# Attention row sums: half of them made by products with ones on TensorE, with their maxima in 512-wide parts

## The diff under test

- An image has 32 blocks of 128 queries and one head (2 halves, 4 heads, 4 blocks). ScalarE made the row sums of all; now it makes those of 16 (kind "a"). They use one PSUM tile, row_ps.
- For the others (kind "p", the first 256 queries of each half) VectorE takes the maximum of 512 keys at a time from part_ps and joins the two parts later. Their row sums are made in sum_ps, by products of a 128 x 32 tile of ones with the first 256 columns of the probabilities, four for each chunk, right after the value products.
- ScalarE copies the value product and these sums from PSUM into norm (evacuate). The sums go through DRAM to a 128 x 8 tile, VectorE inverts them, and they go back through DRAM (gather_sums, spread_inverse). The normalization (finish) stands at place 17 of a half, not at place 1, and reads norm alone.
- The hidden values of the feed-forward part are read out of PSUM by ScalarE, not by VectorE.
- The 3 x 3 convolution goes over the whole image in 9 taps; before it was made of 2 x 9 taps of half an image.
- The tables of places are new, now by number of place from 0 to 63.

```diff
+ACC = UNITS // 2
+EDGE = HALF // 2
 SUM_LAG = 2
 SPLIT_LAG = 2
 UNIT_LEAD = 8
+HID_LAG = 1
+PLACES = HEADS * NT
 def unit_at(place):
-    if place % 2:
+    lead = place + UNIT_LEAD
+    ahead, (g, r) = 1 + lead // PLACES, divmod(lead % PLACES, 4)
+    if r == 3:
         return None
-    lead = place + UNIT_LEAD
-    return (1, lead // 2) if lead < HEADS * NT else (2, (lead - HEADS * NT) // 2)
-CONV_AT = [[14 + 2 * t for t in range(9)], [1 + 2 * t for t in range(9)]]
-DONE_AT = 1
+    return ahead, "a" if r == 1 else "p", g, r // 2
+CONV_AT = [[23, 25, 27, 29, 31], [1, 5, 9, 13]]
+EVACUATE_AT = 3
+P_INVERT_AT = 11
+DONE_AT = 17
 SPLIT_AT, INVERT_AT = 23, 25
-QK_AT = [(0, 0), (1, 1)]
-PROJ_AT = [(2, 2), (3, 0)]
-ROWS_AT, INV_AT = [(6, 1), (14, 1)], [(6, 3), (14, 3)]
-V_AT = [[(12, 2), (12, 2)], [(12, 2), (13, 2)]]
-V_T_AT = [[(13, 0), (13, 2)], [(15, 0), (15, 2)]]
-FC1_AT = [[(7, 1), (7, 2), (9, 0), (9, 2), (11, 3), (12, 0)],
-          [(7, 0), (7, 1), (10, 0), (10, 3), (11, 0), (11, 2)]]
-GELU_AT = [(12, 1), (12, 1)]
-FC2_AT = [[(3, 1), (3, 2), (3, 3)],
-          [(4, 0), (4, 3), (5, 0), (5, 1), (5, 3), (6, 0)],
-          [(7, 3), (8, 0), (8, 3), (9, 0), (9, 2), (9, 3)],
-          [(12, 2), (12, 2), (12, 2), (12, 3), (12, 3), (12, 3)]]
+QK_AT = [0, 5]
+PROJ_AT = [19, 21]
+ROWS_AT, INV_AT = [25, 57], [27, 59]
+V_AT = [[50, 51], [53, 54]]
+V_T_AT = [[53, 61], [56, 61]]
+FC1_AT = [[23, 29, 33, 36, 40, 44],
+          [23, 29, 39, 41, 43, 45]]
+GELU_AT = [49, 49]
+FC2_AT = [[10, 11, 12],
+          [13, 14, 15, 16, 17, 18],
+          [30, 31, 33, 34, 35, 37],
+          [46, 47, 48, 49, 50, 51]]
...
+    part_max = sb(st, "part_max", [P, ACC, 2])
+    row_sum = sb(st, "row_sum", [P, 2, ACC])
+    row_inv = sb(st, "row_inv", [P, ACC])
+    col_sum = sb(st, "col_sum", [P, ACC])
+    col_inv = sb(st, "col_inv", [P, ACC])
+    ones = sb(st, "ones", [P, HD])
...
-    max_ps = [ps(st, f"max_ps{u}", [P, POS]) for u in range(2)]
+    row_ps = ps(st, "row_ps", [P, POS])
+    part_ps = ps(st, "part_ps", [P, HALF])
     pv_ps = ps(st, "pv_ps", [P, HALF])
+    sum_ps = ps(st, "sum_ps", [P, HALF])
...
+    def column(what, g):
+        at = NT // 2 * (g // 2) + g % 2 + (2 if what == "a" else 0)
+        return slice(at, at + 1)
...
             def item(k, u):
+                if not isinstance(k, int) or k > 1:
+                    gather_sums(2 * k - 3, 1)
...
+                if not isinstance(k, int) or k > 1:
+                    spread_inverse(2 * k - 3, 1)
                 if not isinstance(k, int) or k > 0:
                     spread(k - 1, 1 - u, 1)
+                    gather_sums(2 * k - 2, 0)
+                    spread_inverse(2 * k - 2, 0)
                 spread(k, u, 0)
...
-                sp.dma_start(inv_d[hf].rearrange("(a n) -> a n", n=P), inv_t[:]).then_inc(inv_out, 16)
+                sp.dma_start(inv_d[hf, 1].rearrange("h (m n) -> (h m) n", n=P), inv_t[:]).then_inc(inv_out, 16)
+            def gather_sums(half, hf):
+                sp.wait_ge(pv_used, 2 * half + 2)
+                sp.dma_start(col_d[hf], norm[0:P:HD, HALF:HALF + EDGE]).then_inc(col_out, 16)
+                sp.wait_ge(col_out, 16 * half + 16)
+                sp.dma_start(col_sum[:], col_d[hf].rearrange("h (p j) -> (h p) j", j=ACC)).then_inc(col_in, 16)
+            def spread_inverse(half, hf):
+                sp.wait_ge(col_ready, half + 1)
+                sp.dma_start(inv_d[hf, 0].rearrange("h (p j) -> (h p) j", j=ACC), col_inv[:]).then_inc(col_inv_out, 16)
+                sp.wait_ge(col_inv_out, 16 * half + 16)
                 sp.wait_ge(inv_out, 16 * half + 16)
-                wait_from(sp, norm_step, 2 * half - 2)
                 for h in range(HEADS):
-                    sp.dma_start(norm[HD * h:HD * h + HD, at],
-                                 inv_d[hf, HALF * h:HALF * h + HALF].partition_broadcast(HD)).then_inc(norm_in[hf], 16)
+                    sp.dma_start(norm[HD * h:HD * h + HD, HALF:].rearrange("p (t n) -> p t n", t=2),
+                                 inv_d[hf, :, h, :].partition_broadcast(HD)).then_inc(norm_in[hf], 16)
...
+            def evacuate(half):
+                act.wait_ge(pv_done, NT * (half + 1))
+                wait_from(act, norm_step, 2 * half)
+                nc.scalar.activation(norm[:, 0:HALF], pv_ps[:], ACT.Copy).then_inc(pv_used, 1)
+                nc.scalar.activation(norm[:, HALF:HALF + EDGE], sum_ps[:, 0:EDGE], ACT.Copy).then_inc(pv_used, 1)
+            def read_hidden(n, j):
+                t, at = n // 2, slice(HALF * (n % 2), HALF * (n % 2) + HALF)
+                rows = slice(0, ROWS[t])
+                if n % 2 == 0:
+                    act.wait_ge(dft_step, DFT_IMG * fc1_image(j) + DFT_OPS * (t + 1))
+                act.wait_ge(full["fc1"], count("fc1", n, j, 0) + 1)
+                nc.scalar.activation(hid[rows, t, at], bank[rows], ACT.Copy).then_inc(used["fc1"], 1)
             def step(j, q, s, attn, post, prep, ffn):
                 for c in range(CHUNKS):
                     hf, m = divmod(c, NT)
                     for h in range(HEADS):
+                        place = HEADS * m + h
                         if attn:
                             i = HEADS * c + h
                             if h == 0:
                             act.wait_ge(s_full, 64 * j + (i + 1))
                             nc.scalar.activation(prob[c % 2][:, h, :], s_ps[i % 2][:],
                                                  ACT.Exp).then_inc(prob_ready, 1)
-                        ahead, unit = unit_at(HEADS * m + h - SUM_LAG) or (0, 0)
-                        if ahead and (prep if hf + ahead > 1 else attn):
+                        if place == EVACUATE_AT and (attn if hf else post):
+                            evacuate(2 * j + hf - 1)
+                        ahead, what, g, _ = unit_at(place - SUM_LAG) or (0, "", 0, 0)
+                        if what == "a" and (prep if hf + ahead > 1 else attn):
                             half, odd = 2 * j + hf + ahead, (hf + ahead) % 2
-                            if unit == 0:
+                            if g == 0:
                                 wait_from(act, inv_ready, half - 1)
-                            act.wait_ge(max_ready, UNITS * half + (unit + 1))
-                            nc.scalar.activation(max_ps[unit % 2][:], max_ps[unit % 2][:], ACT.Exp,
-                                                 bias=neg_max[:, odd, unit:unit + 1],
-                                                 accum_out=row_sum[:, odd, unit:unit + 1]).then_inc(sum_ready, 1)
-                        if (post if s else ffn) and (c, h) == GELU_AT[s]:
+                            act.wait_ge(max_ready, ACC * half + (g + 1))
+                            nc.scalar.activation(row_ps[:], row_ps[:], ACT.Exp,
+                                                 bias=neg_max[:, odd, column("a", g)],
+                                                 accum_out=row_sum[:, odd, g:g + 1]).then_inc(sum_ready, 1)
+                        if (post if s else ffn) and HEADS * c + h - HID_LAG in FC1_AT[s]:
+                            read_hidden(FC1_AT[s].index(HEADS * c + h - HID_LAG), j)
+                        if (post if s else ffn) and HEADS * c + h == GELU_AT[s]:
                             gelu(q, s)
...
+            def invert_columns(half):
+                dve.wait_ge(col_in, 16 * half + 16)
+                wait_from(dve, col_inv_out, 16 * half)
+                nc.vector.reciprocal(col_inv[:], col_sum[:]).then_inc(col_ready, 1)
             def finish(j, hf):
                 at, half = slice(HALF * hf, HALF * hf + HALF), 2 * j + hf
                 flat = att[:].rearrange("p a b -> p (a b)")
-                dve.wait_ge(pv_done, NT * (half + 1))
+                dve.wait_ge(pv_used, 2 * half + 2)
                 dve.wait_ge(norm_in[hf], 16 * HEADS * (j + 1))
-                nc.vector.tensor_tensor(norm[:, at], pv_ps[:], norm[:, at], ALU.mult).then_inc(norm_step, 1)
+                nc.vector.tensor_tensor(norm[:, 0:HALF], norm[:, 0:HALF], norm[:, HALF:],
+                                        ALU.mult).then_inc(norm_step, 1)
                 dve.wait_ge(norm_step, 2 * half + 1)
-                dve.wait_ge(conv_taps, 9 * half + 9)
-                nc.vector.tensor_tensor(flat[:, at], flat[:, at], norm[:, at], ALU.add).then_inc(norm_step, 1)
-            def maximum(half, odd, unit):
-                dve.wait_ge(max_full, UNITS * half + (unit + 1))
-                nc.vector.tensor_reduce(neg_max[:, odd, unit:unit + 1], max_ps[unit % 2][:], op=ALU.max,
-                                        axis=AX.X, negate=True).then_inc(max_ready, 1)
+                dve.wait_ge(conv_taps, 9 * j + 9)
+                nc.vector.tensor_tensor(flat[:, at], flat[:, at], norm[:, 0:HALF], ALU.add).then_inc(norm_step, 1)
+            def maximum(half, odd, what, g, part):
+                if what == "a":
+                    dve.wait_ge(row_full, ACC * half + (g + 1))
```

(135 more changed lines are left out.)

11 lines of the change are left out of this document (5 added, 6 removed).

## What the kernel has to compute

```python
def attention(x, qkv_w, proj_w, pe_w):          # 4 heads, KEY_DIM 16, HEAD_DIM 32, n = 1024
    qkv = conv1x1(x, qkv_w).reshape(b, NUM_HEADS, 2 * KEY_DIM + HEAD_DIM, n)
    q, k, v = jnp.split(qkv, [KEY_DIM, 2 * KEY_DIM], axis=2)
    attn = jax.nn.softmax(jnp.einsum('bhdn,bhdm->bhnm', q, k) * SCALE, axis=-1)
    out = jnp.einsum('bhdj,bhij->bhdi', v, attn).reshape(b, c, h, w)
    out = out + dwconv3x3(v.reshape(b, c, h, w), pe_w)
    return conv1x1(out, proj_w)

def fmffn(x, fc1_w, fc1_b, cw, fc2_w, fc2_b):   # HID 340, windows of 4 x 4
    t = gelu(einsum('bhwc,oc->bhwo', t, fc1_w) + fc1_b)
    f = rfft2(windows of t) * complex(cw)
    return einsum('bhwo,co->bhwc', irfft2(f), fc2_w) + fc2_b

for i in range(3):
    bf = bf + attention(bf, qkv_w[i], proj_w[i], pe_w[i])
    bf = bf + fmffn(bf, fc1_w[i], fc1_b[i], cw[i], fc2_w[i], fc2_b[i])
```

## The kernel as it stood

| | |
|---|---|
| time, median of 3 runs | 5023.74 us (5019.97 to 5028.73) |
| span of the profiled execution | 5026.6 us |
| busy over the span | TensorE 4178.9, VectorE 3832.9, ScalarE 3731.6, GpSimd 2365.2 us |
| busy in 700 us of the layers (2000 to 2700) | TensorE 597.03, VectorE 559.26, ScalarE 586.49, GpSimd 370.08 us |
| granted TensorE clock there | 0.96 of full speed |
| share of the chain that ended last | TensorE 30%, issue 19%, VectorE 14%, ScalarE 9%, GpSimd 9%, DMA 5% |
| the same product of one pair of images and of the next, in the chain | 2351.40 and 2528.74 us |

### One profiled run, no edit

One profiled execution on the slowest core, in us unless ns is written; L12 is line 12 of the kernel. 1 busy time (PEld: TensorE's weight loads), 2 busy tenths in 40 slices (PEclk: granted clock), 3 DMA queues, 4 the chain that ended last, 5 costly groups with the idle time before them and its releaser, 6 DMA issues.

```text
span 5026.6 us, 70360 instructions
## 1 busy us (share of the span) xinstructions
PE 4178.9 (83%) x17522; PEld 1490.7 (30%) x17522; DVE 3832.9 (76%) x4911; ACT 3731.6 (74%) x6655; POOL 2365.2 (47%) x3621
## 2 busy tenths in 40 slices
PE   4798687888888888888888888888888888888887
PEld 1233222332232233223223323322332332233234
DVE  7894487778878887887877788778887878888732
ACT  1221388888888888888888888888888888888842
POOL 6300005436544743644564374456437436544754
PEclk9898798999999999999999999999998999999988
DMA  5324222212112121221212121121311212121135
GB/s 204 142 108 188 69 47 54 44 24 45 26 35 36 26 45 25 47 52 31 41 26 43 26 42 29 26 46 24 72 26 34 38 26 44 25 43 29 26 138 201
DMA packets 128910, 283.48 MB, mean 56 GB/s; under 512 B 31088, under 2 KB 37744, under 8 KB 121712
## 3 DMA queue, kind: packets, MB, share of 16 engines
q1 hardware_dynamic: 128624, 280.95, 23.3%
HBM read 189.76 MB, written 91.10 MB: 56 GB/s over the span
## 4 chain that ended last, share of the span: by engine, by line
PE 30%; issue 19%; DVE 14%; ACT 9%; POOL 9%; DMA 5%; SPq 2%; DVEq 1%; ACTq 0%; POOLq 0%
PE bank L1440 8%; PE pv_ps L1472 7%; PE max_ps L1487 5%; DVE neg_max L1242 5%; PE s_ps L1458 4%; ACT max_ps L1175 4%; DMA k_st<-parts_scratch 4%; ACT prob L1165 3%; PE bank L1422 3%; POOL z L1070 3%; POOL z L1018 2%; POOL tmp L1018 2%; DMA parts_scratch<-parts 1%; DVE att L1280 1%; POOL hid L1018 1%
## 5 line engine op out<-in xcount | busy, mean ns | idle before, releaser
L1242 DVE TENSOR_REDUCE neg_max<-max_ps 128x1 f32<-128x1024 f32 x1536 | 1865.7, 1218 | 573.5 <-PE max_ps L1487 523.5
L1165 ACT ACTIVATE prob<-s_ps 128x512 f32<-128x512 f32 x3072 | 1756.0, 612 | 598.8 <-PE s_ps L1458 586.4
L1175 ACT ACTIVATE max_ps<-max_ps,neg_max 128x1024 f32<-128x1024 f32 x1536 | 1698.0, 1105 | 81.2 <-DVE neg_max L1242 79.3
L1487 PE MATMUL max_ps<-k_st,q_st 96*128 96x512 bf16 x3072 | 968.4, 398 | 432.1 <-ACT max_ps L1175 318.7
L1458 PE MATMUL s_ps<-q_st,k_st 99*128 99x512 bf16 x3072 | 1185.0, 396 | 79.2 <-ACT prob L1165 58.9
L1472 PE MATMUL pv_ps<-prob,v_t 128*32 128x512 f32 x6144 | 876.3, 644 | 1.0 <-ACT prob L1165 1.0
L1070 POOL TENSOR_TENSOR z<-tmp 128x256 f32<-128x256 f32 x144 | 101.0, 727 | 1483.2 <-DVE tmp L1331 1481.3
L1458 PEld LDWEIGHTS s_ps<-q_st,k_st 99*128 99x128 bf16 x3072 | 303.1, 99 | 1116.7 <-ACT prob L1165 822.0
L1018 POOL TENSOR_TENSOR tmp<-hid 128x512 f32<-128x512 f32 (+1 forms) x288 | 325.5, 1182 | 654.2 <-ACT hid L1152 639.8
L1280 DVE SCALAR_TENSOR_TENSOR att<-v,w_pe,att 128x496 f32<-128x496 f32 (+3 forms) x768 | 589.5, 768 | 0.1
L1440 PE MATMUL bank<-z,w_fc 128*128 128x256 f32 (+3 forms) x2304 | 516.4, 359 | 46.8 <-DVE v L1308 24.8
(11 more groups left out here) (125 smaller groups left out, 3855.2 us busy)
## 6 DMA issues: line engine op xcount, KB each, us to landing
parts_scratch<-parts SPq DMA_DIRECT2D x48, 768.0 KB, 3.6
q_st<-parts_scratch SPq DMA_DIRECT2D x288, 128.0 KB, 6.2
k_st<-parts_scratch SPq DMA_DIRECT2D x288, 128.0 KB, 6.6
xa<-in_x SPq DMA_DIRECT2D x32, 1024.0 KB, 7.7
norm<-inv_scratch SPq DMA_DIRECT2D x384, 64.0 KB, 2.0
x_scratch<-xa SPq DMA_DIRECT2D x16, 1024.0 KB, 4.1
x<-x_scratch SPq DMA_DIRECT2D x12, 1024.0 KB, 5.5
fc_freq_scratch<-fc_f SPq DMA_DIRECT2D x3, 3072.0 KB, 9.8
```

What stands on the lines that cost most here:

```text
L1165: nc.scalar.activation(prob[c % 2][:, h, :], s_ps[i % 2][:], ACT.Exp).then_inc(prob_ready, 1)
L1175: nc.scalar.activation(max_ps[unit % 2][:], max_ps[unit % 2][:], ACT.Exp, bias=neg_max[:, odd, unit:unit + 1], accum_out=row_sum[:, odd, u ...
L1242: nc.vector.tensor_reduce(neg_max[:, odd, unit:unit + 1], max_ps[unit % 2][:], op=ALU.max, axis=AX.X, negate=True).then_inc(max_ready, 1)
L1487: last = nc.tensor.matmul(max_ps[unit % 2][:, keys], q_st[at][0:KQ, h, first:first + P], k_st[at][0:KQ, h, keys], start=True, stop=True)
```

## Forecast, written ahead of the run

Three engines taking turns bound the kernel, with TensorE to become the bound at about 78 us an image. A pair takes 2 x 78 + 10 waiting + about 8 imbalance, 174 us against 177.3, giving 4945 us, range 4800 to 5140.

## Measured

Slower: a run takes 21.0% more time than it did.

| | before | after |
|---|---|---|
| median time | 5026.23 us (4 runs, 5019.97 to 5038.81) | 6090.98 us (4 runs, 6059.64 to 6095.75) |
| span of the profiled execution | 5026.6 us | 6091.6 us |
| granted TensorE clock, mean of the span | 0.944 | 0.907 |

The kernel after takes 1.2101 times as long (95% interval 1.208 to 1.2123). It is 1065 us slower, 44.4 us for each of the 24 pairs of images.

A forecast was written before the change was run, and what follows sets the result against it.

The forecast's parts named there:

- ScalarE falls from 74 to 59 us an image, VectorE from 71 to 68: In the layers, ScalarE loses half its row sums, 21.2 us, and gains some 5.5; VectorE sheds read-outs and convolution cost.
- The products with ones hold TensorE 8 us an image: On TensorE, 16 added groups of products with ones, half as wide as the value products, cost 8 us an image.
- step 3: In the layers, TensorE packs at its full clock to about 78 us of unavoidable work an image and becomes the bound.
- 8 us of imbalance: In the sum for a pair of images, a rest of about 8 us added for imbalance.
- step 4: Before an image's first normalization, inverse sums spread behind the stack transfers on one queue cost 5 to 15 us a pair.
- The adverse case: Inverse transfers queue fully behind the stack, VectorE stops about 15 us in even images, 7 in odd; 182 us a pair, 5135 us.

## Review

### Why the prediction was wrong

The forecast was 4945 us (4800 to 5140); the kernel took 6091 us, 1.21 times the time before.

**The main cause.** The change gave the three engines about the work that was planned, but in an order in which they stand and wait for each other: 707 of the 1065 us came back by two moves in that order, with all work kept. The largest single part is one queue. The inverse of the column sums was issued behind twelve large transfers for the next image; VectorE waited for it 9.8 us an image, and TensorE with it, since the projection comes next in its order. With the inverse issued ahead of those transfers, and nothing else changed, the kernel took 5641.17 us, 450 of the 1065 us less.

**What holds the other 615 us.** In a chunk (four places, four blocks of scores) TensorE's value and ones products, 1.4 us together, left ScalarE without scores. ScalarE's row exponential then kept TensorE from the next row product, which writes the same PSUM tile. With the inverse first and the value and ones products two places later the kernel took 5384.36 us, with the same work: another 257 us. With the products with ones left out too (ScalarE writes the constant 1 for their sums) it took 5210.56 us: another 174 us.

Shortening ScalarE's row exponentials to 8 columns, with the inverse first, gave 270 us (5370.86 us, one run). But the wait for the row exponential is not new: TensorE waited 6.5 us an image for it in the kernel before (263.4 of 3600 us, which hold 40.7 images) and 4.7 with the inverse first. What grew there is TensorE's busy time, by 9.2 us an image, and its idle time in all, by 4.1:

```profile
1000.00:4600.00 3600.00, 3067.19 (x13821) 1073.02 (x13820) 2884.48 (x3684) 3032.26 (x5420) 1892.31 (x2950) 0.96 0.20 36
```

That is the kernel before (TensorE first, GpSimd last, then the granted clock): TensorE was busy 75.3 us an image there and idle 13.1. With the inverse first it was busy 84.5 and idle 17.2.

Some 185 us over the 5026 of before (3.9 us an image) were not taken apart. In the kernel that has the late values and no ones, TensorE was busy 76.0 us an image and idle 16.4, so most of this rest is waiting. One wait there has no counterpart in the kernel before: in every second image TensorE waits for GpSimd's transform, 63.0 us in 3600 us, 1.6 us an image, and the products behind it run at the half clock (2.08 us against 1.05). Other candidates, seen in the trace with the inverse first, are TensorE's waits for the hidden values that ScalarE now reads (44.9 us in 3600 us, 1.3 us an image) and before the projection (41.5 us, 1.2 us an image). None was tried by itself.

The value products stand at the same place in the kernel before as after, and moving them there wasn't tried. So the runs show that the time after hangs on this order, and not what it cost before. Nor was a second tile for the row product tried, for want of PSUM.

**Step by step.**

1. *ScalarE falls from 74 to 59 us an image, VectorE from 71 to 68.* Right within 3 us. With the inverse first, in 3600 us that hold 35.4 images, ScalarE was busy 2185.50 and VectorE 2433.29 us, 62 and 69 us an image:

```profile
1000.00:4600.00 3600.00, 2991.94 (x16554) 1103.88 (x16547) 2433.29 (x3385) 2185.50 (x3928) 1586.44 (x2566) 0.95 0.18 33
```

2. *The products with ones hold TensorE 8 us an image.* On TensorE they do, 0.54 us in each of 16 chunks. In the time they cost 3.6 us an image (174 us of 48 images). Without them, at the old order, TensorE's busy time fell only from 84.5 to 79.5 us an image and its idle time rose from 17.2 to 18.0. The granted clock was lower there, 0.916 over the span against 0.938; how much of the difference that makes was not tried.

3. *ScalarE's relief lets TensorE pack its work at the full clock to 78 us an image, and only 8 us of imbalance are left in a pair.* This is the step that failed most. The sum took the load of the busiest engine and added a small rest: 2 x 78 + 8 = 164 us a pair, without the wait of step 4. With the inverse first, and that wait all but gone, a pair took 203.3 us: TensorE was busy 84.5 us an image, not 78, and stood idle 34 us a pair, not 8. That is some 25.6 us a pair more than before (615 / 24), although ScalarE had 13 us an image less to do (62 against 74.5). In the kernel before, where half of the row exponentials were cut to 8 columns, ScalarE's busy time fell from 74.5 to 61.0 us an image, and that brought 66 us in all, 1.4 us an image. The relief was worth little, as ScalarE had idle time already (it was busy 74.5 of 88.4 us an image); its wait for scores rose from 12.0 to 39.0 us an image, more than the work that it lost.

4. *Waiting for the inverse sums costs 5 to 15 us a pair.* The mechanism was right and the size was off. It was 18.8 us a pair (450 / 24). The adverse case, in which the small transfer queues fully behind the large ones, is the one that occurred, and with it went a half-speed clock: 0.50 of full speed from 2285 to 2290 us, behind a wait of TensorE of 7.92 us.

5. *The adverse case, full queueing, comes to 182 us a pair and 5135 us.* It named the right mechanism but added it to the same sum of loads, so it held none of the loss of step 3 and ended 956 us short.

The Trainium skill (DMA: Bandwidth & Descriptors, Queues, rings and completion order) says that "on each SDMA engine descriptors are consumed in ring order". The trace agrees: 4 KB issued behind twelve transfers of 128 KB landed 8.65 us later, when the last of those landed.

### What to carry to other kernels

When three engines are each 75 to 85% busy in a fixed order, a sum of loads bounds the time from below and says little of what it will be. Draw the loop from one use of a single buffer to the next through every engine, place by place, and count as its length what each engine must finish before it may issue. Then try the neighbouring places, since such a drawing can mislead: the one made here forecast a gain from moving the value and ones products one place earlier, and that move cost 382 us, while two places later gained 257 us. Issue a small transfer on which an engine waits ahead of bulk on the same queue; here that alone was worth 450 us.

### What the runs showed of the hardware

- A 4 KB transfer took 8.65 us to land behind twelve transfers of 128 KB on the same queue. Its median over the whole run was 1.5 us, so the median hides the one that matters.
- Four fp32 products on 32 columns each, with 256 columns moving, held TensorE 0.54 us, those with 512 columns 0.88 us (2312.56 to 2313.44), in the kernel with the inverse first. One fp32 product on 128 columns with 512 columns moving held it 0.97 us (2291.87 to 2292.84 in the kernel after), so four narrow ones side by side cost about what one wide one does.
- TensorE's granted clock fell to 0.50 (1.2 of 2.4 GHz) and rose again to 1.00: around one wait in the kernel after, in which TensorE had nothing to do for 7.92 us, it was 0.93 from 2272 to 2282 us, 0.50 from 2285 to 2290, and 1.00 from 2292 to 2302. The Trainium skill (TensorE: Matmul & The Clock Gate, What's actually happening) puts the rate down to how busy the engine has been of late. The runs agree in that leaving the products with ones out, with the inverse first, lowered the mean over the span from 0.938 to 0.916.
